# Selective scan and mixture of experts on one core: the first expert tile taken from the first chunk's routing, the short routing order in every chunk, and the down weights loaded in halves

### Which function is being tuned?

```python
x = x + scan_ref(layernorm(x))
x = x + moe_ref(layernorm(x))

# scan_ref(x):                                   D_STATE = 16, DT_RANK = 128
x_dbl = jnp.einsum('bld,ed->ble', x, x_proj_w)   # -> delta_r (128), B (16), C (16)
delta = jax.nn.softplus(jnp.einsum('blr,dr->bld', delta_r, dt_proj_w) + dt_proj_b)
A = -jnp.exp(A_log)
h = jnp.exp(delta_t[..., None] * A) * h + (delta_t * u_t)[..., None] * B_t   # for each token t in turn
y_t = jnp.einsum('bdn,bn->bd', h, C_t)
return y + u * D[None, None, :]

# moe_ref(x):
router_input = x * rsqrt(mean(x ** 2) + 1e-06) * rsqrt(512) * router_scale
logits = router_input @ router_logits            # choices: the two largest of 8
weights = softmax(logits) / (sum over the two chosen)
gate_out = ragged_dot(x sorted by expert, w_gate)            # 512 -> 2 x 512
activation = jax.nn.gelu(gate_out[:, 0, :]) * gate_out[:, 1, :]
expert_outputs = ragged_dot(activation, linear) * per_expert_scale
out = sum over k of expert_outputs[token, k] * weights
```

### Which lines change?

The first table is made after chunk 0, for one tile. That tile's weights are asked for in step 36 of chunk 1, its rows go to a place of their own (half of the second gate and up buffer), and its gate and up run in steps 0 to 7 of chunk 2; the pieces of tile 1 begin in step 40 of chunk 2. Before, those of tile 0 began in step 36. All chunks from 1 on have the epilogue order that only chunk 1 had (chunk 0 keeps the long one, the last its own). `w_down` is loaded in two halves, each asked for when the matmuls on it are done. The residual plus skip term (`x1 = x_in + xn * D`) of chunks 1 and 2 is made by TensorE (identity and diagonal matmuls) with a copy by ScalarE; GpSimd makes it for the others as before. The store of `x1` moves from step 7 to 33, the load of the next `x` from step 2 of a chunk to step 54 of the chunk before, and the softplus pieces are 3 steps apart where they were 2.

```diff
     PER_CHUNK = TOP_K * CH // P
-    FULL = [0, 0] + [PER_CHUNK * c + 1 for c in range(1, LAST)]
+    FULL = [0] + [PER_CHUNK * c + 1 for c in range(LAST)]
     TILES = (TOP_K * T - E) // P + E
-    FIRST_TILE = {b: FULL[b] for b in range(1, LAST)}
-    FIRST_TILE[LAST] = FULL[LAST]
-    QUOTA = {b: FULL[b + 1] - FULL[b] for b in range(1, LAST)}
+    FIRST_TILE = {b: FULL[b] for b in range(NC)}
+    QUOTA = {b: FULL[b + 1] - FULL[b] for b in range(LAST)}
     QUOTA[LAST] = TILES - FULL[LAST]
...
+        d_diag = w_gu[:, 1, 0, 0:DM].rearrange("p (k j) -> p k j", j=P)
+        first_xt = w_gu[:, 1, 1, 0:DM]
         xt = sb("xt", [P, XTR, DM])
...
-        EPI = dict(dv_st=3, sp_x1=7, gp_r=14, ac_n=12, gp_rms=15, gp_tag=16, pe_x2=14, ac_x2=15, pe_lgT=19,
+        EPI = dict(dv_st=3, sp_x1=33, gp_r=14, ac_n=12, gp_rms=15, gp_tag=16, pe_x2=14, ac_x2=15, pe_lgT=19,
                    ac_lgT=23, pe_lg=24, dv_route=25, ac_ex=26, pe_rank=26, dv_place=28, dv_table=30, gp_rows=35, per=1)
-        EPI_FIRST = dict(dv_st=3, sp_x1=7, gp_r=13, ac_n=10, gp_rms=14, gp_tag=15, pe_x2=11, ac_x2=12, pe_lgT=14,
+        EPI_FIRST = dict(dv_st=3, sp_x1=33, gp_r=13, ac_n=10, gp_rms=14, gp_tag=15, pe_x2=11, ac_x2=12, pe_lgT=14,
                          ac_lgT=16, pe_lg=17, dv_route=18, ac_ex=19, pe_rank=19, dv_place=21, dv_table=22, gp_rows=28, per=2)
...
-        SP_XIN, DV_ST, GP_R, AC_XN, PE_U, AC_U = 2, 12, 24, 22, 29, 30
+        SP_XIN, DV_ST, GP_R, AC_XN, PE_U, AC_U = 54, 12, 24, 22, 29, 30
         PE_RK, AC_RK, PE_CB, AC_CB, PE_CT, AC_CT, SP_B = 37, 41, 42, 46, 47, 48, 47
-        PE_Z, AC_Z, GP_DELTA, GP_BASE = 47, 48, 57, 42
+        PE_Z, AC_Z, GP_DELTA, GP_BASE = 44, 45, 54, 42
         SP_AHEAD = 12
...
+        PE_BASED, PE_BASE, AC_BASE = 2, 56, 57
...
         UP, ROWS_T, DOWN = KB, 2 * KB, 2 * KB + 1
-        FIRST_SLOT = 2 * UNITS + 36
-        ROWS_OUT = {b: 31 if b == 1 else 39 if b < LAST else 36 for b in FIRST_TILE}
+        FIRST_SLOT = 2 * UNITS + 40
+        ROWS_OUT = {b: 48 if b == 0 else 34 for b in FIRST_TILE}
         GP_ADD = 8
...
                 return None, s, EPI
-            return c - 1, s, EPI_FIRST if c == 2 else EPI if c < NC else EPI_END
+            return c - 1, s, EPI if c == 1 else EPI_FIRST if c < NC else EPI_END
...
-            at = EPI
+            at = EPI_FIRST
             passes = 4.3 - 1
...
             passes -= 1 * (s in range(PE_U, PE_U + 2 * KB, 2)) + 2 * (s - PE_RK in range(KB)) + 2 * (s - PE_CB in range(KB))
-            passes -= 2 * (s in range(PE_Z, PE_Z + 2 * KB, 2)) + 1 * (s == PE_CT) + 1 * (s == at["pe_lg"])
+            passes -= 2 * (s in range(PE_Z, PE_Z + 3 * KB, 3)) + 1 * (s == PE_CT) + 1 * (s == at["pe_lg"])
             return max(0.8, passes)
...
         per_chunk = sum(room(s) for s in range(UNITS))
-        piece_step = {(-1, ROWS_T): FIRST_SLOT - 3}
+        piece_step = {(-1, ROWS_T): 2 * UNITS - 2}
+        for r in range(PIECES):
+            piece_step[0, r] = 2 * UNITS + r if r < ROWS_T else FIRST_SLOT - 3
         st, held, begun = FIRST_SLOT, 0.0, 0
-        for g in range(TILES + 1):
+        for g in range(1, TILES + 1):
             for r in range(PIECES):
...
         first_step = {b: (b + 1) * UNITS + ROWS_OUT[b] for b in FIRST_TILE}
-        gate_up_at = {piece_step[g - 2, ROWS_T - 1] + 1 if g >= 2 else FIRST_SLOT - 10 + 4 * g: g for g in range(TILES)}
+        gate_up_at = {piece_step[g - 2, ROWS_T - 1] + 1 if g >= 3 else FIRST_SLOT - 10 + 4 * g if g >= 1 else UNITS + 36:
+                      g for g in range(TILES)}
         rows_at = {}
...
             rows_at[max(asked, first_step[batch_of(g)], max(rows_at, default=0) + 1)] = g
-        down_at = {FIRST_SLOT if g == 0 else piece_step[g, PIECES - 1] + 1 if g <= TWO else piece_step[g - 1, PIECES - 1] + 2: g
-                   for g in range(TILES)}
-        assert len(gate_up_at) == len(rows_at) == len(down_at) == TILES
+        down_at = {}
+        for g in range(TILES):
+            for half in range(2):
+                if g == 0:
+                    asked = FIRST_SLOT
+                elif g <= TWO:
+                    asked = piece_step[g, DOWN + KB // 2 * (half + 1) - 1] + 1
+                else:
+                    asked = piece_step[g - 1, PIECES - 1] + 2
+                down_at.setdefault(asked, []).append((g, half))
+        assert len(gate_up_at) == len(rows_at) == TILES
+        def rows_of(g):
+            return xt[:, g % XTR] if g else first_xt
...
                         take_turn(st, st - s + AC_U + 2 * k, "u", c, k)
+                if s - PE_BASE in range(TB) and c <= PE_BASED:
+                    take_turn(st, st + AC_BASE - PE_BASE, "base", c, s - PE_BASE)
                 for what, first, last in (("rk", PE_RK, AC_RK), ("cb", PE_CB, AC_CB), ("ct", PE_CT, AC_CT)):
...
                 for k in range(KB):
-                    if s == PE_Z + 2 * k:
-                        take_turn(st, st - s + AC_Z + 2 * k, "z", c, k)
+                    if s == PE_Z + 3 * k:
+                        take_turn(st, st - s + AC_Z + 3 * k, "z", c, k)
             for g, r in pieces_at.get(st, ()):
...
+        def bases(c):
+            return TB * (c - PE_BASED if c > PE_BASED else 0)
+        def base_made(eng, c, t):
+            if 1 <= c <= PE_BASED:
+                taken_away(eng, "base", c, t)
+            else:
+                eng.wait_ge(S["base_ready"], bases(c) + t + 1)
...
             def load_x(c):
-                wait(sp, "base_ready", c * TB)
+                if c >= 1:
+                    for t in range(TB):
+                        base_made(sp, c - 1, t)
                 sp.dma_start(x_in[:], x[c * CH:(c + 1) * CH, :].rearrange("(b p) d -> p b d", p=P))\
...
             def load_gate_up(g):
-                wait(sp, "tables", batch_of(g))
+                wait(sp, "tables", batch_of(g) + 1)
+                if g == 1:
+                    full(sp, "base", PE_BASED, TB - 1)
+                    full(sp, "xT", 0)
                 if g >= 2:
...
-            def load_down(g):
+            def load_down(g, half):
...
                 elif g >= 1:
-                    full(sp, "o", g - 1 if g <= TWO else g - 2)
+                    before = g - 1 if g <= TWO else g - 2
+                    if half:
+                        full(sp, "o", before)
+                    else:
+                        sp.wait_ge(S["down_half"], before + 1)
                 e = sp.value_load(t_exp[0:1, g:g + 1], min_val=0, max_val=E - 1)
-                sp.dma_start(down_w[b][:], expert_weights[bass.ds(e, 1), :, :, 2 * H:2 * H + DM].rearrange("a p k w -> (a p) k w"))\
-                  .then_inc(w_down_in[b], 16)
+                ks = slice(half * KB // 2, (half + 1) * KB // 2)
+                sp.dma_start(down_w[b][:, ks], expert_weights[bass.ds(e, 1), :, ks, 2 * H:2 * H + DM].rearrange("a p k w -> (a p) k w"))\
+                  .then_inc(w_down_in[b][half], 16)
...
                 b = batch_of(g)
-                wait(sp, "tables", b)
+                wait(sp, "tables", b + 1)
                 sp.wait_ge(S["rows_out"], rows_sent(b))
...
                     sp.wait_ge(S["pads_placed"], 16 * E)
-                if g >= XTR:
+                if g > XTR:
                     full(sp, "xT", g - XTR)
-                else:
-                    full(sp, "y", EARLY, g)
+                elif g >= 1:
+                    full(sp, "y", EARLY, g % XTR)
                 wait(sp, "added", (g - AUXR + 1) * 16)
...
                 e = sp.value_load(t_exp[0:1, g:g + 1], min_val=0, max_val=E - 1)
-                sp.dma_start(xt[:, g % XTR], sorted_rows[bass.ds(row, P), 0:DM]).then_inc(xt_in[g % XTR], 16)
+                sp.dma_start(rows_of(g), sorted_rows[bass.ds(row, P), 0:DM]).then_inc(xt_in[g % XTR], 16)
                 sp.dma_start(aux[:, g % AUXR, 0:1], sorted_rows[bass.ds(row, P), TAG:TAG + 1],
...
             store_b(0)
+            load_x(1)
             for m in range(1, SP_AHEAD // KB):
...
                         inverse_root(0, "var_ready", "var_eps_ready", "rstd_ready", "stats_ready", c + 1)
-                    if s in range(GP_BASE, GP_BASE + 2 * TB, 2):
+                    if s in range(GP_BASE, GP_BASE + 2 * TB, 2) and c > PE_BASED:
                         skip(c, (s - GP_BASE) // 2)
-                    if s in range(GP_BASE + 1, GP_BASE + 1 + 2 * TB, 2):
+                    if s in range(GP_BASE + 1, GP_BASE + 1 + 2 * TB, 2) and c > PE_BASED:
                         residual(c, (s - GP_BASE - 1) // 2)
-                    if s in range(GP_DELTA, GP_DELTA + 2 * KB, 2):
-                        time_step(c, (s - GP_DELTA) // 2)
-                        times_u(c, (s - GP_DELTA) // 2)
+                    if s in range(GP_DELTA, GP_DELTA + 3 * KB, 3):
+                        time_step(c, (s - GP_DELTA) // 3)
+                        times_u(c, (s - GP_DELTA) // 3)
                 if st in add_at:
...
+            def copy_base(c, t):
+                full(ac, "base", c, t)
```

(60 more changed lines are left out.)

### Where does the old version spend its time?

The page is one execution under the profiler, slowest core; times in us unless marked ns, Lnnn a source line. Parts: engine busy times, 40 slices in busy tenths (PEclk is TensorE's granted clock), DMA queues, the critical chain, the costliest instruction groups (busy, mean ns, idle before and its releaser), DMA issues. The chain is left out here.

```text
span 1493.2 us, 24974 instructions
## 1 busy us (share of the span) xinstructions
PE 1316.1 (88%) x8222; PEld 977.7 (65%) x8222; DVE 1069.6 (72%) x1545; ACT 873.1 (58%) x1367; POOL 1015.3 (68%) x904
## 2 busy tenths in 40 slices
PE   4687786568989998999899989998979989999996
PEld 2344443336777677767776777676757778888874
DVE  2998997999989999999899989997999200000000
ACT  4677666645765676567656765675555433434432
POOL 4999979969966998699769976997683521111111
PEclk9798899888999999999999999999999999999998
DMA  3112220334697869786978697768786899999994
GB/s 108 49 32 72 71 86 30 99 145 154 211 295 228 256 222 302 246 257 220 322 226 257 217 305 243 254 219 273 251 285 204 285 354 348 338 330 338 327 337 127
DMA packets 152337, 333.00 MB, mean 223 GB/s; under 512 B 31312, under 2 KB 31824, under 8 KB 152208
## 3 DMA queue, kind: packets, MB, share of 16 engines
q1 hardware_dynamic: 136144, 293.31, 57.4%
q0 software_dynamic: 16064, 38.09, 11.1%
HBM read 284.36 MB, written 47.00 MB: 222 GB/s over the span
## 5 line engine op out<-in xcount | busy, mean ns | idle before, releaser
L569 POOL TENSOR_TENSOR dbu<-du,brep 128x512 f32<-128x512 f32 x512 | 674.5, 1434 | 97.6 <-DVE h L881 81.9
L881 DVE TENSOR_TENSOR_SCAN h<-bank,state,dbu 128x512 f32<-128x512 f32 x512 | 647.3, 1272 | 37.5 <-ACT bank L725 31.0
L1190 PEld LDWEIGHTS bank<-xT,w_gu 128*128 128x128 f32 x4544 | 532.6, 192 | 48.8 <-issue 48.8
L725 ACT ACTIVATE bank<-delta,a_neg 128x512 f32<-128x512 f32 x512 | 352.5, 690 | 340.1 <-DVE h L881 337.9
L1190 PE MATMUL bank<-xT,w_gu 128*128 128x128 f32 x4544 | 548.7, 276 | 0.4 <-issue 0.4
L1126 PEld LDWEIGHTS bank<-ident,h 128*128 128x128 f32 x2048 | 248.1, 147 | 256.6 <-DVE x L897 82.8
L1126 PE MATMUL bank<-ident,h 128*128 128x128 f32 x2048 | 330.4, 287 | 95.9 <-DVE x L897 70.4
L897 DVE SCALAR_TENSOR_TENSOR x<-bank,ct,x 128x512 f32<-128x512 f32 x440 | 320.1, 728 | 34.0 <-PE bank L1126 33.7
L598 POOL DMA_INDIRECT out<-ysb,aux x71 | 112.3, 1582 | 286.2 <-ACT ysb L786 223.9
L993 DVE TENSOR_TENSOR act<-act,bank 128x512 f32<-128x512 f32 x71 | 48.5, 683 | 287.1 <-PE bank L1190 287.1
L1202 PE MATMUL bank<-w_down,act 128*128 128x512 f32 x432 | 216.4, 617 | 26.3 <-issue 24.7
(11 more groups left out here) (136 smaller groups left out, 924.8 us busy)
## 6 DMA issues: line engine op xcount, KB each, us to landing
w_gu<-expert_weights SPq DMA_DIRECT2D x71, 2048.0 KB, 9.6
w_down<-expert_weights SPq DMA_DIRECT2D x54, 1024.0 KB, 8.8
brep<-b_rows SPq DMA_DIRECT2D x127, 256.0 KB, 5.3
xt<-sorted_rows SPq DMA_DIRECT2D x71, 256.0 KB, 7.5
delta<-expert_weights SPq DMA_DIRECT2D x17, 1024.0 KB, 9.8
x_in<-x SPq DMA_DIRECT2D x8, 1024.0 KB, 7.9
out<-x SPq DMA_DIRECT2D x8, 1024.0 KB, 12.1
aux<-sorted_rows SPq DMA_DIRECT2D x142, 0.5 KB, 6.2
```

The lines of the kernel that those rows point to most:

```text
L569: gp.tensor_tensor(dbu[:, st % BR], du[:, c % 2, k], brep[:, m % BRR], ALU.mult).then_inc(S["dbu_ready"], 1)
L725: nc.scalar.activation(da[st % DAR][:], delta[:, c % 2, k], ACT.Exp, scale=a_neg[:, k, n:n + 1])\
L881: V.tensor_tensor_scan(h[:, m % HG, k], da[st % DAR][:], dbu[:, st % BR], state[:, n, k:k + 1], ALU.mult, ALU.add).then_inc(S["scan_done"], 1)
L1190: last = nc.tensor.matmul(ring_bank(what, g)[:, j * P:(j + 1) * P], w_gu[:, g % 2, k, half * H + j * P:half * H + (j + 1) * P], xT[:, g % ...
```

### How long did it take before?

| | |
|---|---|
| time, three runs | 1488.23, 1496.84, 1497.01 us, median 1496.84 |
| the profiled execution | 1494.94 us, of which the span of the profile is 1493.2 us |
| busy share of the span | TensorE 88%, weight load 65%, VectorE 72%, ScalarE 58%, GpSimd 68% |
| scan on VectorE | 512 times, 1272 ns each, the first at 34.0 us and the last at 1145.5 us |
| gate and up, matmuls | 4544, 276 ns each, 548.7 us |
| bytes moved | 333.00 MB, mean 223 GB/s |

### Did it help?

The edit cost 2.3% of the run time.

The changed kernel takes 1527.33 us (median of 4 runs, 1525.15 to 1528.03), the kernel before 1493.28 us (four runs too, 1488.23 to 1497.01). The ratio is 1.0231, with a 95% interval of 1.0205 to 1.0257: it is 34 us slower, where 18 us faster was forecast. The profiled execution spans 1526.2 us; before it was 1493.2 us.

The account below looks back on a forecast made before the run. TensorE was taken to bound the kernel from the middle of chunk 2, with VectorE close behind. Terms of 5 + 10 + 3 = 18 us off 1496.84 gave 1479 us, range 1461 to 1495.

Parts of the forecast that it names:

- earlier start of the tiles: Chunk 2: tile 1 begins at step 40, about 8 steps after step 36 before; half a tile's slot gained, 5 us.
- late down weights: TensorE's 24.7 us in 9 stops ahead of down matmuls, read as late `w_down`; somewhat less than half removed, 10 us.
- short routing order: Routing bunched into fewer steps in each chunk's epilogue; put at zero, together with the spread softplus.
- The way named to the other side: Bunched routing makes VectorE late for TensorE's transposes; 22.4 us of waits double, down waits stay: about 1514 us; slower, chance 0.10.
- GpSimd in chunks 0 and 1: Taking skip and residual work from GpSimd there gives perhaps 3 us, since VectorE stays the limit.

### Why was the prediction wrong?

The forecast was 1479 us, 18 us faster (5 from the earlier start of the tiles, 10 from late down weights, 3 from GpSimd), with the short routing order put at zero. The kernel took 1527.33 us, 34 us slower.

**The main cause.** The change puts two handoffs between engines where the consumer's order has no time for them, in each of the chunks 3 to 7, and TensorE stops 51.4 us in all. Five times it waits 5.8 us for ScalarE's copy of transposed rows (29.3 us), which is queued behind a decay, behind a scan, behind the table on VectorE: in the new plan of steps the table and this handoff fall in one step. Five times it waits 4 to 5 us for the first rows of a new table (22.1 us), asked for one step before they are transposed. With the copy moved one step up the kernel took 1496.04 us, with the transpose two steps down 1502.09 us, with both 1472.49 us: 31, 24 and 55 us less than the change, by the ratios to the kernel before (1.0231 for the change, 1.0025, 1.0069 and 0.9865).

**The step that failed: the shift of the steps against each other was put at nothing.** The short routing order stood at zero, and the earlier start of the tiles as a gain of 5 us without a cost. I took the order of steps for a matter of load. Load did not change: VectorE is 136.55 us busy in chunk 4 before and 137.45 after. What changed is which piece of a tile falls in the table's step. Before, the table (5.7 us on VectorE) lay in step 30, and TensorE ran 5.52 us of gate and up under it. After, it lies in step 22, where the plan has a transpose, the down matmuls and the next gate and up; the copy between them is in step 23 of ScalarE's order, and so behind the table. The load of the rows went from 6 steps ahead of its use to 1. Both could be worked out of the diff by writing down, for one chunk, the steps of table, transpose, copy, gate and load in both kernels.

The same plan, worked out with one part of the change at a time, tells which part brings the handoffs there. With the short order alone, the table's step holds the last down piece of one tile and gate and up of the next, no transpose, and the first rows are transposed in step 45, as before. With the earlier start and the long order, the table's step (30) holds a transpose, the down matmuls and the next gate and up, and the first rows are transposed in step 35, before that order has sent them (it does so in steps 35 to 42). So by the plan it is the earlier start that brings both handoffs into the wrong place; the short order only lets the rows come early enough to run at all. No run took the two apart, and this stays worked out and not measured.

**The way named to the other side did not happen.** It was that TensorE's waits on VectorE double from 22.4 us. They are 27.7 us from 300 to 1190 us, where the kernel before has 31.1 in the same stretch. The time lost is near what that way gave (1514 us), by another mechanism.

**Late down weights, 10 us of 24.7 us of waits: right, and rather small.** The 24.7 us in nine stops are gone. With `w_down` in halves alone the kernel before took 1478.53 us (ratio 0.9917), 12 us less. With the moved load of `x` and store of `x1` alone the stops went too, to 1.5 us, but the kernel took 1496.08 us (ratio 1.0040): the store in step 33 held GpSimd's skip term up for 35.5 us, and the scans waited 20.0 us for GpSimd, where they had waited 5.4. I had counted the moves as help; alone they were none. In the changed kernel the store also takes part in the second stop: back in step 7, the rows of one tile land in 8.26 us and not 10.56, and the kernel took 1506.62 us, 21 us less than the change.

**Start of the tiles, 5 us: somewhat small as a gain.** The plan counts TensorE's work in passes, 25 for a tile, and at the end of each chunk from chunk 2 on the changed kernel is 19 passes ahead. That is three quarters of a tile, where the forecast had half; at 11.0 us a tile it is 8 us, an estimate. From the start of the last scan to the end, the kernel before takes 347.7 us, with the halves alone 349.2 and with the moves alone 346.9; the changed kernel takes 340.9, and the four kernels made from it 339.1 to 341.8. So some 7 us belong to the start behind the scan; what it is worth in the whole time was not run alone.

**GpSimd in chunks 0 and 1, 3 us: nothing.** Without the skip and residual work, GpSimd is busy 119.09 us where it was 130.24 (30 to 170 us), and the scan of chunk 2 begins at 264.3 us in both kernels. VectorE is the limit there, at 130.15 of 140 us.

Without the two stops the change takes 1472.49 us, a ratio of 0.9865 or 20 us less than the kernel before. The sum of the gains was near (18 us), in part by luck, as one term was too large and two too small; the losses were not seen. The halves alone gave 12 of the 20 us.

### What carries over to other kernels?

When engines follow one list of steps, moving a long job on one engine, or starting one stream of work earlier, changes what stands behind the long job on all others. Write down, for one period, the step of each handoff (produced, copied, used) beside that of the longest job: a copy that stands in its engine's order behind an instruction that waits for the long job is late by the whole of it, however free that engine is. An early request is worth nothing if the consumer moves up with it, and a bulk transfer moved out of one stage has to be followed to its next waiter.

### What did the runs show of the hardware?

Removed stops gave back about their own length: 55 us, about 6 either way, for 51.4 us. But the sum has another side. In chunk 4 TensorE is busy 142.45 us at a granted clock of 0.97 with the stops, and 139.82 us at 1.00 without them, for the same work (936 and 935 matmuls), so 2.6 us of the 11 us by which the chunk is longer lie in TensorE's busy time and in no wait. Behind one first stop, the windows of the changed kernel and of the one with the copy early show where: stretch, length, busy times, clock, DMA, GB/s.

```profile
469.74:474.70 4.96, 4.96 (x26) 4.96 (x27) 0.96 (x1) 3.71 (x5) 4.44 (x4) 0.58 1.05 338
463.64:466.50 2.86, 2.86 (x27) 2.86 (x26) 2.65 (x13) 0.00 (x0) 2.04 (x2) 1.00 1.00 347
```

The same 24 gate and up matmuls take 4.90 us behind the stop and 2.84 without it; four transposes behind a stop on the rows take 1.12 us, and 0.60 where there was none. So a stop of 4 to 6 us costs more than its own length here, by the matmuls at the lower clock behind it. Part of the cost comes back: TensorE then waits less on VectorE, 3.9 us in chunks 3 to 6 with the stops and 10.7 without them.

A whole 1 MB store lands in 13.5 us in the changed kernel (median of eight), and in 8.6 us with the store back in step 7; in the kernel before, which has it in step 7 too, it takes 12.1 us, so the step alone does not set it. Issued 4 us ahead of the 256 KB load of tile 9's rows, it goes with a landing of 10.56 us for that load, where it is 8.26 without it.
